# Expert up weights stored in DRAM as eight separated blocks of rows

## The edit

The DRAM tensor of the lifted weights gets a shape of 8 blocks of 16 rows for each expert, with one unused row behind each block, so that the blocks don't touch. The two puts become sixteen, one for each block and half of the experts. The load of an expert's weights reads 8 x 16 rows in place of 128 adjoining ones; its destination is the same.

```diff
+SPREAD = 8
-    up_weights = nc.dram_tensor("up_weights", (E, D, H), f32, kind="Internal").ap()
+    up_weights = nc.dram_tensor("up_weights", (E, SPREAD, D // SPREAD + 1, H), f32, kind="Internal").ap()
@@
-        ... up_parts = ..., 2 * 16
+        ... up_parts = ..., 2 * SPREAD * 16
@@
             for c in range(2):
                 sp.wait_ge(up_sb, 4 * (c + 1))
-                sp.dma_start(up_weights[c * E // 2:(c + 1) * E // 2, :, :].rearrange("e d h -> d e h"),
-                             raw_up[:, c * W:(c + 1) * W].rearrange("d (e h) -> d e h", h=H)).then_inc(up_put, 16)
+                for k in range(SPREAD):
+                    some = slice(k * D // SPREAD, (k + 1) * D // SPREAD)
+                    sp.dma_start(up_weights[c * E // 2:(c + 1) * E // 2, k, 0:D // SPREAD, :].rearrange("e d h -> d e h"),
+                                 raw_up[some, c * W:(c + 1) * W].rearrange("d (e h) -> d e h", h=H)).then_inc(up_put, 16)
             sp.wait_ge(up_put, up_parts)
@@
                             sp.dma_start(WUP[:, u, a, :],
-                                         up_weights[ds(e, 1), :, :].rearrange("o d h -> (o d) h")).then_inc(up_in[u], 16)
+                                         up_weights[ds(e, 1), :, 0:D // SPREAD, :].rearrange("o k d h -> (o k) d h")).then_inc(up_in[u], 16)
```

More of the change, by code:

```diff
@@ L275, in build @@
         block = ctx.enter_context(nc.Block())
-        router_weights, attn_weights, down_weights, raw_parts, up_parts = 3 * 16, 6 * 16, 2 * 16, 16, 2 * 16
+        router_weights, attn_weights, down_weights, raw_parts, up_parts = 3 * 16, 6 * 16, 2 * 16, 16, 2 * SPREAD * 16
         @block.sync
```

## What the kernel has to compute

```python
def ffn(x, Wr, br, W1, b1, W2, b2):          # E=16 experts, D=128, H=256
    probs = softmax(x @ Wr + br)
    w, idx = top_k(probs, 2); w = w / sum(w)
    comb = scatter(idx, w)                   # tokens x 16, two non-zero
    h = gelu(einsum('td,edh->teh', x, W1) + b1)
    o = einsum('teh,eho->teo', h, W2) + b2
    return x + einsum('teo,te->to', o, comb)

x = x + 0.5 * ffn(layernorm(x), ...)
x = x + attn(layernorm(x), ...)              # projections, complex scan, gate, output
x = x + 0.5 * ffn(layernorm(x), ...)
```

## Baseline

| what | value |
|---|---|
| time, median of 3 runs | 988.01 us (979.32 to 988.49) |
| the profiled execution's own time | 978.76 us |
| its span | 977.0 us |
| TensorE matmul busy | 723.5 us (74%) |
| TensorE weight load busy | 603.8 us (62%) |
| GpSimd busy | 593.1 us (61%) |
| VectorE busy | 533.8 us (55%) |
| ScalarE busy | 505.1 us (52%) |
| DMA moved | 167.13 MB in 188847 packets, mean 171 GB/s |

### Profiler output for the unedited kernel

One profiled execution on the slowest core, in us unless ns is written; L12 is line 12 of the kernel. 1 busy time (PEld: TensorE's weight loads), 2 busy tenths in 40 slices (PEclk: granted clock), 3 DMA queues, 4 the chain that ended last, 5 costly groups with the idle time before them and its releaser, 6 DMA issues.

```text
span 977.0 us, 15784 instructions
## 1 busy us (share of the span) xinstructions
PE 723.5 (74%) x4409; PEld 603.8 (62%) x4410; DVE 533.8 (55%) x1281; ACT 505.1 (52%) x1064; POOL 593.1 (61%) x551
## 2 busy tenths in 40 slices
PE   4776788775876878886778868785978657778761
PEld 4245788774356874476753767634968647768561
DVE  7993002005779946699664898566875554010201
ACT  1211456455767527767368675575674324544341
POOL 2277451565687746868747657568667555565545
PEclk9995799999868978977879679995999879999985
DMA  9994588774037642346632268231667527778763
GB/s 325 301 379 139 161 229 245 204 211 135 32 106 207 170 143 76 105 127 188 204 105 74 65 184 241 87 106 41 198 183 250 156 60 201 222 214 231 228 201 104
DMA packets 188847, 167.13 MB, mean 171 GB/s; under 512 B 18977, under 2 KB 176481, under 8 KB 187745
## 3 DMA queue, kind: packets, MB, share of 16 engines
q1 hardware_dynamic: 120736, 106.83, 37.2%
q0 software_dynamic: 16384, 33.72, 11.5%
q10 hardware_dynamic: 51648, 25.63, 8.9%
HBM read 104.57 MB, written 61.51 MB: 170 GB/s over the span
## 4 chain that ended last, share of the span: by engine, by line
PE 43%; DVE 15%; issue 14%; ACT 13%; another core or an unknown queue 7%; DMA 5%; SPq 3%; ACTq 0%; DVEq 0%
PE bank L760 14%; PE bank L777 13%; PE bank L837 7%; DMA WUP<-up_weights 4%; PE bank L849 3%; PE bank L750 3%; ACT eo L513 2%; SPq L333 2%; DVE XL L942 1%; PE bank L686 1%; ACT hidT L505 1%; PE bank L732 1%; DVE X L953 1%; ACT kv L475 1%
## 5 line engine op out<-in xcount | busy, mean ns | idle before, releaser
L460 POOL DMA_INDIRECT got<-rows_out,IDX x256 | 290.9, 1136 | 176.9 <-ACT eo L513 73.7
L760 PE MATMUL bank<-xsT,WUP 128*128 128x128 f32 x1564 | 234.3, 297 | 62.1 <-ACT xsT L524 36.2
L777 PE MATMUL bank<-W,hidT 128*128 x1564 | 226.1, 290 | 57.8 <-ACT hidT L505 45.3
L760 PEld LDWEIGHTS bank<-xsT,WUP 128*128 128x128 f32 x1564 | 213.1, 211 | 70.8 <-issue 58.4
L777 PEld LDWEIGHTS bank<-W,hidT 128*128 128x128 f32 x1564 | 203.7, 203 | 68.3 <-issue 66.1
L439 POOL DMA_INDIRECT rows_in<-XL,IDX x128 | 152.8, 1193 | 109.4 <-DVE IDX L1005 40.3
L447 POOL DMA_INDIRECT rows_in<-XL,IDX x128 | 136.8, 1069 | 88.3 <-ACT eo L513 42.2
L513 ACT ACTIVATE eo<-bank,xs 128x128 f32<-128x128 f32 x391 | 122.3, 366 | 118.6 <-PE bank L777 67.5
L505 ACT ACTIVATE hidT<-bank 128x512 f32<-128x512 f32 x200 | 118.1, 590 | 123.2 <-PE bank L760 65.3
L524 ACT ACTIVATE xsT<-bank 128x256 f32<-128x256 f32 x200 | 73.8, 376 | 70.1 <-PE bank L750 35.9
L837 PE MATMUL bank<-XT,WA 128*128 128x512 f32 x192 | 95.3, 658 | 18.5 <-DVE qg L1052 10.5
(11 more groups left out here) (144 smaller groups left out, 879.5 us busy)
## 6 DMA issues: line engine op xcount, KB each, us to landing
WUP<-up_weights SPq DMA_DIRECT2D x400, 128.0 KB
xs<-rows_in SPq DMA_DIRECT2D x100, 258.0 KB
rows_out<-eo ACTq DMA_DIRECT2D x91, 256.0 KB
rows_in<-kv SPq DMA_DIRECT2D x16, 774.0 KB, 12.1
X<-in_L_attn_x SPq DMA_DIRECT2D x4, 1024.0 KB, 7.2
rows_in<-XL,IDX POOLq DMA_INDIRECT x256
got<-rows_out,IDX POOLq DMA_INDIRECT x256
out<-X SPq DMA_DIRECT2D x4, 1024.0 KB
```

What stands on the lines that cost most here:

```text
L460: pool.indirect_dma_start(got[:, k, j, :], None, rows_out[SLOT[f, g, half]][0:rows, :], bass.IndirectOffsetOnAxis(IDX[:, g, j, k:k + 1], 0 ...
L760: ins = pe.matmul(ps[2 + u % 2][:, k * P:(k + 1) * P], WUP[:, u, a, c * P:(c + 1) * P], xsT[:, u % 2, a * P:(a + 1) * P], start=True, stop ...
L777: ins = pe.matmul(o, hidT[:, v, (2 * a + c) * P:(2 * a + c + 1) * P], W2[:, ds(e * H + c * D, D)], start=(c == 0), stop=(c == 1))
```

## Forecast, written ahead of the run

The prediction took the eight DMA engines carrying all up weights as the bound in the busy slices: 15 to 20% more on 293 us, about 50 us, little elsewhere, giving 1040 us, range 993 to 1105 us.

## On the chip

The kernel now needs 5.5% more time.

| | before | after |
|---|---|---|
| time, median of 10 runs each | 980.36 us | 1033.49 us |
| span of the profiled execution | 977.0 us | 1037.7 us |
| ratio after to before | | 1.0553 (95% interval 1.0514 to 1.0592) |
| TensorE matmul busy, mean granted clock | 723.5 us, 0.86 | 741.1 us, 0.838 |

What follows compares the result with a forecast made beforehand.

Steps and rivals of the forecast that it cites:

- Eight engines, the same eight: Up-weight loads: assumed dealt out by outermost dimension, so eight blocks reach always the same eight of 16 DMA engines.
- The price: Up weights, 52.4 MB, on eight engines: busy share 1.02 from 95 to 150 us, 0.93 from 150 to 250.
- No work is removed ... What moves is their distribution: The 400 up-weight loads: each keeps its 128 KB, and only their distribution over the DMA engines changes.
- TensorE's idle time for weights: Expert products: TensorE lost 27.9 us in 26 waits for up weights, prefetched up to four pairs ahead.
- Where the time is lost: Twelve slices behind the setup at DMA share 0.7 or more, 293 us: 15 to 20% more time, about 50 us.
- slices at 0.6 and below: Slices with DMA share 0.6 or less: they have room and should add little.
- the busy slices: Twelve slices at DMA share 0.7 or more, 24.4 us each: need about 1.1 on the eight engines.
- The puts: Setup: sixteen puts in place of two fall into the wait for the first scatter, mostly hidden.

## Afterwards

### Why the prediction was right in direction and size, and where its reasons fell short

**Main cause.** Stored as eight separated blocks, each weight load runs on 8 of the 16 DMA engines and takes SyncE 617 ns to issue in place of 333. Both delay the weights. With the weights in one piece on 16 engines, a SyncE step (one load of rows, four of weights) lengthened from 3.3 to 4.9 us costs 1.9%. With SyncE relieved (experts fixed ahead of time, so that it reads and computes no expert number), eight blocks on eight engines cost 3.2% (about 2.4 to 4.0) against one piece on 16 engines, relieved in the same way: 999.84 us is 1.021 of the kernel before on its chip, 959.14 us is 0.989. In the densest stage each of the two is enough: from 100 to 200 us TensorE did 633 products before (620 in a second trace of the same program), 570 with the long SyncE step alone, 580 with the eight blocks alone, 571 with both. Over the whole kernel the product, 1.019 x 1.032 = 1.052, is close to the measured 1.055, but that the two simply add up is not shown: in the dense stage they don't.

**Eight engines, the same eight: borne out.** The prediction assumed that a load is dealt out by its outermost dimension. The packets of SyncE's queue fell from 120,736 to 117,760, which is 8 fewer completion records for each of 400 loads, less 224 for the added puts; with sixteen and with four blocks the counts were 120,960 and 116,032, which fit 16 and 4 engines a load to the packet.

The Trainium skill, page "DMA: Bandwidth & Descriptors", section "Why a DMA increments its semaphore by 16 and not by 1", says that the number of engines is the largest up to 16 that divides the slowest dimension longer than 1 on both sides. The packet counts agree. The same section of the Trainium skill says that they are the lowest-numbered ones. No row here names an engine, but weight packets in flight stay at 9 or fewer for 98% of the time, so the sets overlap.

**The price, taken as bytes on eight engines that become full: a part.** The prediction had these engines at 1.02 of their time in the first expert stage. The 16 engines' mean share from 100 to 200 us is 0.64 after the change, 0.26 of it packets of weights; if the rest is spread evenly, the eight are at about 0.90 (an estimate from the packets' times), and just so with SyncE relieved. So in the dense stage this step is right with SyncE out of the way: 580 products with all bytes on eight engines, 641 with half of them, 651 on 16 engines. But over the whole kernel half the bytes gave back 1.0% of the 3.2% (975.55 us, 1.0105 of the kernel before), and in the kernel as changed none (1037.85 us in one run against 1033.49).

**The step that failed: "No work is removed ... What moves is their distribution".** Work was added, on SyncE. The 400 issues grew from 333 to 617 ns (median), and the register load of each step from 272 to 466, so that two pairs need 4.8 us of SyncE's time at the least, against about 4.0 us that TensorE needs for them. SyncE's share of the chain of waits rose from 3 to 10%. TensorE's idle time for weights, which the prediction gave as 27.9 us, is 17.9 without what is counted twice, and rose to 32.4. With sixteen blocks, on 16 engines, an issue still lasts 540 ns and the time is 1000.07 us, 2.1% up, which the prediction's reasoning could not give. The remaining 77 ns go with eight engines, and so does the longer register load (282 ns with sixteen blocks). The same section of the Trainium skill says that SyncE itself posts the completions of the engines that a load doesn't use; that would be work added to the issue, but no row shows it apart.

**Where the time is lost: half missed.** The prediction put 15 to 20%, about 50 us, on the 293 us of slices with DMA shares of 0.7 and more, and little on slices at 0.6 and below, as they have room. Cut at the same GELU instructions, the busy slices lost 29.0 us (10%) and the others 31.6, of which 19.8 in the seven slices at 0.6. Two traces of the same program differ by 1 us or less in each of these. So the loss reaches well beyond the slices that the prediction named; which of the two costs acts there was not measured apart.

**The puts: right.** With sixteen in place of two, the first pair comes 2.8 us later.

So it is partly luck that 1040 us came out near 1033.49. The busy slices were overrated by about 20 us and the others underrated by about 30, and one cost was priced where there were two.

**What stays open.** Why the block form costs about 2% with fixed experts, and over 4% with the long SyncE step, when only half of the bytes are loaded (1037.85 us in a single run, 1.061 of the kernel before, against 1.014 for one piece on 16 engines). The landings don't show it: issued 0.62 us apart, those loads landed 0.66 us apart. Sixteen blocks on 16 engines with SyncE relieved were not run; they would tell the block form from the eight engines. The granted clock differs (0.84 in that single run, 0.858 on its counterpart on 16 engines; TensorE's busy time 753.4 against 728.5 us for the same instructions), but whether it is cause or effect of the gaps was not tried. Also open is how much of the changes outside the dense stages is only another meeting of the interleaved groups, and why the register load grows with loads on eight engines.

### What to carry to other kernels

Look at how a load is dealt out before its layout is touched: the number of packets in the queue, with its small completion records, tells how many DMA engines a load uses. A source that is no longer one contiguous piece can also make its issue longer; where a queue issues several loads in each step of the loop, compare the shortest step of the issuing engine with the pace of the engine it feeds (here 4.8 against about 4 us). To find what a part costs, relieve it and also lengthen it on its own, each against a control with the same relief: without the control on 16 engines the eight blocks would have seemed to cost 2.1% and not 3.2%. Where steps are picked by their length in one trace, count them in a second trace of the same program as well: here the picked steps were 22 us longer in it though nothing had changed.

### What the runs showed of the hardware

- An issue on SyncE lasts 333 ns for 128 KB from one contiguous piece, 540 ns from sixteen separated blocks, 617 ns from eight. With experts fixed ahead of time it is 446 ns contiguous and 575 ns for eight blocks.
- Half the bytes don't shorten the issue: 617 ns with 512-byte rows as with 1,024-byte ones.
- The register load that reads expert numbers on SyncE between such loads takes 272 ns (median) with one contiguous piece and 282 with sixteen blocks, both on 16 engines, but 466 with eight blocks on 8 engines and 464 with four on 4.
- Four blocks leave four engines a load: SyncE's longest issue rises from 1.8 to 3.2 us, and the time by 15%.
- A register load whose value nothing uses does not reach the chip: with 400 of them added, SyncE's trace still has 100.
